# Router logits with tokens on partitions from one set of products, and a new order of work on every engine

### Which function is being tuned?

```
x = x + attn(layernorm(x)) ;  x = x + ffn(layernorm(x))
attn: scores = q @ k.T * 0.25 ; within a block of 32 keys on the diagonal, later keys are masked
      w = softmax over each block of keys ; only blocks at or before the query's own count
      out = sum over blocks of w @ v, divided by (sum of w + 1e-6), then @ Wo.T
ffn:  logits = hs @ router_gate.T                      # 8 numbers per token
      the two experts with the largest probabilities, their probabilities divided by their sum
      h = up * silu(gate), with gate and up from hs @ expert_gate_up[e] ; out = h @ expert_down[e]
```

### Which lines change?

`rt` now takes the tokens as stationary operand: for each half of the batch (128 tokens) and each of the four pairs of high or low half of the features, the 128 columns of `x2_h` or `x2_l` are loaded as weights and the 16 columns of the router's parts are moved through. Eight products with 16 moving columns stand where four with 256 stood, and the result has tokens on partitions, with two sets of 8 numbers for each half. `lS`, `lparts`, `lt` and the table `add_parts` go. DVE adds the two sets itself: it copies one to `logit`, and adds the other to it from PSUM. All five lists are written anew.

```diff
-            nc.scalar.copy(lparts[:, :], bank[0:2 * NE, 0:S]).then_inc(drained["rt"], 1)
...
-                    dve.wait_ge(ready["lt"], b + 1)
-                    nc.vector.tensor_copy(logit[:, :, :], bank_of("lt", b)[:, 0:TT * NE].rearrange("p (t e) -> p t e", t=TT))\
-                        .then_inc(drained["lt"], 1)
-                    dve.wait_ge(drained["lt"], b + 1)
+                    both = bank_of("rt", b)[:, 0:TT * 2 * NE].rearrange("p (t a e) -> p t a e", t=TT, a=2)
+                    dve.wait_ge(ready["rt"], b + 1)
+                    nc.vector.tensor_copy(logit[:, :, :], both[:, :, 0, :]).then_inc(half_logit, 1)
+                    dve.wait_ge(half_logit, b + 1)
+                    nc.vector.tensor_tensor(logit[:, :, :], both[:, :, 1, :], logit[:, :, :], ALU.add).then_inc(drained["rt"], 1)
+                    dve.wait_ge(drained["rt"], b + 1)
...
-                    for n in range(2 * KT):
-                        last = pe.matmul(bank[0:2 * NE, 0:S], wr_parts[:, n // 2, :, :].rearrange("p a e -> p (a e)"),
-                                         (x2_h, x2_l)[n % 2][:, n // 2, :], start=(n == 0), stop=(n == 2 * KT - 1))
+                    for t in range(TT):
+                        for n in range(2 * KT):
+                            last = pe.matmul(bank[:, 2 * NE * t:2 * NE * (t + 1)], (x2_h, x2_l)[n % 2][:, n // 2, P * t:P * (t + 1)],
+                                             wr_parts[:, n // 2, :, :].rearrange("p a e -> p (a e)"),
+                                             start=(n == 0), stop=(n == 2 * KT - 1))
                     last.then_inc(ready["rt"], 1)
-                if stage == "lt":
-
-                    pe.wait_ge(drained["rt"], b + 1)
-                    for t in range(TT):
-                        last = pe.matmul(bank[:, NE * t:NE * (t + 1)], lparts[:, P * t:P * (t + 1)], add_parts,
-                                         start=True, stop=True)
-                    last.then_inc(ready["lt"], 1)
...
-    "PV:0.3@4 B:0.7@56 PV:0.4@1 PV:0.5@2 PV:0.6@7 PV:0.7@4 v:2@3 xT:3@0 oT:0@1 A:2.0@56 A:2.1@27 A:2.2@43 A:2.3@56 "
...
+    "PV:0.3@4 PV:0.4@5 PV:0.5@6 PV:0.6@1 B:0.7@27 B:1.0@43 B:1.1@05 PV:0.7@6 v:2@2 PV:1.0@7 PV:1.1@1 oT:0@4 xT:3@3 "
+    "B:1.2@05 B:1.3@62 wo:0@7 q:3@1 k:3@4 A:2.0@05 A:2.1@36 A:2.2@27 A:2.3@14 x2T:0@0 PV:1.2@5 PV:1.3@3 B:1.4@62 "
```

More of the change, by code:

```diff
@@ L100 @@
 C_BEFORE = C_NORM + TT
-C_ADD = C_BEFORE + NE * NE
-C_IOTA = C_ADD + NE
+C_IOTA = C_BEFORE + NE * NE
 C_BASE = C_IOTA + MAP_W
@@ L157 @@
     "A:1.7@27 B:0.0@03 B:0.1@45 B:0.2@61 PV:0.0@2 PV:0.1@7 PV:0.2@0 mT:1@3 B:0.3@45 B:0.4@61 B:0.5@27 B:0.6@30 "
[27 rows of a table removed]
[27 rows of a table added]
 )
-PRODUCTS = ("oT", "wo", "xT", "q", "k", "x2T", "rt", "lt", "mT", "v", "cn", "tT", "gu", "hT", "dn")
+PRODUCTS = ("oT", "wo", "xT", "q", "k", "x2T", "rt", "mT", "v", "cn", "tT", "gu", "hT", "dn")
 def units(text):
@@ L243, in preln_block_attention_moe @@
         norm = cst[:, C_NORM:C_NORM + TT]
-        before = cst[:, C_BEFORE:C_ADD].rearrange("p (a b) -> p a b", a=NE)
-        add_parts = cst[0:2 * NE, C_ADD:C_ADD + NE]
+        before = cst[:, C_BEFORE:C_IOTA].rearrange("p (a b) -> p a b", a=NE)
         iota = cst[:, C_IOTA:C_IOTA + MAP_W]
@@ L278, in preln_block_attention_moe @@
         x2_h, x2_l = (sb(f"x2_{n}", [P, KT, S], F32R) for n in "hl")
-        lparts = sb("lparts", [2 * NE, S], F32)
         logit = sb("logit", [P, TT, NE], F32)
@@ L349, in preln_block_attention_moe @@
         halved, quartered = sem("halved"), sem("quartered")
+        half_logit = sem("half_logit")
         lmax_done, ldiff_done, lexp_done = sem("lmax_done"), sem("ldiff_done"), sem("lexp_done")
@@ L556, in _ @@
                             .then_inc(exp_done, 1)
-                if stage == "lS":
-                    bank = bank_of("rt", b)
-                    act.wait_ge(ready["rt"], b + 1)
-                    wait(act, ready["lt"], b)
-                    nc.scalar.copy(lparts[:, :], bank[0:2 * NE, 0:S]).then_inc(drained["rt"], 1)
                 if stage == "top":
@@ L1137, in constants @@
     e = np.arange(NE)
-    c[:, C_BEFORE:C_ADD] = (e[None, :] < e[:, None]).reshape(-1)[None, :]
-    c[0:2 * NE, C_ADD:C_ADD + NE] = np.arange(2 * NE)[:, None] % NE == e[None, :]
+    c[:, C_BEFORE:C_IOTA] = (e[None, :] < e[:, None]).reshape(-1)[None, :]
     c[:, C_IOTA:C_IOTA + MAP_W] = np.arange(MAP_W)[None, :]
```

### What did one profiled run look like?

One profiled execution on the slowest core, in us unless ns is written; L12 is line 12 of the kernel. 1 busy time (PEld: TensorE's weight loads), 2 busy tenths in 40 slices (PEclk: granted clock), 3 DMA queues, 4 the chain that ended last, 5 costly groups with the idle time before them and its releaser, 6 DMA issues.

```text
span 427.3 us, 9562 instructions
## 1 busy us (share of the span) xinstructions
PE 348.1 (81%) x3107; PEld 326.8 (76%) x3107; DVE 296.6 (69%) x757; ACT 178.3 (42%) x377; POOL 205.1 (48%) x394
## 2 busy tenths in 40 slices
PE   1655579689996969988998999889879898778970
PEld 0655469679996969887997999789779887768960
DVE  1421987578774678976887985889756876757993
ACT  4244117625661134353543436326445445353320
POOL 5442156608872252886654298605341831453333
PEclk9987869979997698998998999999989999999996
DMA  8269963992585381293289259213486155664423
GB/s 187 74 138 208 147 163 119 156 282 67 141 128 100 60 114 39 87 184 90 72 147 309 78 143 169 76 38 124 142 287 215 51 168 166 180 198 155 129 82 112
DMA packets 51656, 59.00 MB, mean 138 GB/s; under 512 B 4696, under 2 KB 44632, under 8 KB 51416
## 3 DMA queue, kind: packets, MB, share of 16 engines
q1 hardware_dynamic: 48920, 51.04, 49.5%
q0 software_dynamic: 2688, 7.34, 5.7%
HBM read 30.58 MB, written 27.79 MB: 137 GB/s over the span
## 4 chain that ended last, share of the span: by engine, by line
PE 37%; DMA 23%; DVE 12%; POOL 10%; issue 9%; SPq 6%; ACT 2%; POOLq 0%; DVEq 0%; ACTq 0%
PE bank L935 14%; DMA KS<-parts_d 11%; PE bank L1045 8%; DMA back<-done_d,back_slot 5%; SPq L441 4%; POOL back L679 3%; DVE nmax L732 3%; PE bank L1009 3%; PE bank L1031 2%; DMA x<-x 2%; PE bank L1090 1%; POOL parts L630 1%; POOL oblk L648 1%; PE bank L1012 1%; DMA rows_d<-xn,slot 1%
## 5 line engine op out<-in xcount | busy, mean ns | idle before, releaser
L1045 PE MATMUL bank<-VB,PT 128*128 128x68 f32 x768 | 94.8, 281 | 0.0
L1045 PEld LDWEIGHTS bank<-VB,PT 128*128 128x128 f32 x768 | 92.1, 198 | 0.3
L732 DVE TENSOR_REDUCE nmax<-bank 128x12 f32<-128x384 f32 x128 | 62.8, 550 | 29.2 <-PE bank L1012 29.1
L555 ACT ACTIVATE PT<-bank 128x384 f32<-128x384 f32 x128 | 54.7, 493 | 47.7 <-PE bank L1034 24.4
L742 DVE TENSOR_TENSOR oblk<-bank,linv 128x384 f32<-128x384 f32 x64 | 54.2, 848 | 8.1 <-POOL o_sb L657 6.0
L648 POOL TENSOR_TENSOR oblk<-oblk 128x128 f32<-128x128 f32 x64 | 31.5, 492 | 45.5 <-DVE oblk L742 45.2
L1009 PE MATMUL bank<-KS,QS 96*128 96x256 bf16 x128 | 40.5, 316 | 14.9 <-DMA KS<-parts_d 14.9
L679 POOL DMA_INDIRECT back<-done_d,back_slot x28 | 26.7, 953 | 41.7 <-DVE x L926 19.5
L1031 PE MATMUL bank<-QS,KS 120*128 120x256 bf16 x128 | 36.0, 281 | 0.9 <-DMA QS<-max_d 0.9
L667 POOL DMA_INDIRECT rows_d<-xn,slot x28 | 27.7, 989 | 15.9 <-issue 8.2
L935 PE MATMUL bank<-xt_h,wqkv_h 128*128 128x256 f32 x64 | 23.0, 360 | 14.9 <-DVE xt_l L717 14.8
(11 more groups left out here) (167 smaller groups left out, 1032.7 us busy)
## 6 DMA issues: line engine op xcount, KB each, us to landing
parts_d<-parts SPq DMA_DIRECT2D x16, 384.0 KB, 3.3
KS<-parts_d SPq DMA_DIRECT2D x48, 128.0 KB, 6.8
rows_d<-wo_h SPq DMA_DIRECT2D x16, 384.0 KB, 4.1
raw<-rows_d SPq DMA_DIRECT2D x44, 128.0 KB
done_d<-y_sb SPq DMA_DIRECT2D x22, 256.0 KB, 2.9
QS<-parts_d SPq DMA_DIRECT2D x8, 384.0 KB, 5.3
x<-x SPq DMA_DIRECT2D x8, 256.0 KB, 6.6
QS<-parts_d SPq DMA_DIRECT2D x8, 256.0 KB, 7.3
```

What stands on the lines that cost most here:

```text
L555: nc.scalar.activation(PT[k % 2][:, h % 2, :], bank_of("B", b, k, h % 2)[:, 0:SC], ACT.Exp, scale=SCALE)\
L732: nc.vector.tensor_reduce(nmax[:, 0:NC_, h], bank_of("A", b, k, h % 2)[:, 0:SC] .rearrange("p (c s) -> p c s", s=BS), AX.X, ALU.max, negat ...
L1045: last = pe.matmul(o[:, dst:dst + PW], PT[k % 2][:, n, src:src + P], v[:, t, 2 * k + n, :], start=True, stop=True)
```

### How fast was the old version?

| | us |
|---|---|
| median of 3 runs (lowest, highest) | 429.24 (426.27, 431.43) |
| the profiled execution's own time | 429.05 |
| its span, from the first to the last instruction | 427.3 |
| PE busy | 348.1 (81%) |
| DVE busy | 296.6 (69%) |
| POOL busy | 205.1 (48%) |
| ACT busy | 178.3 (42%) |
| mean granted clock of TensorE, as a share of 2.4 GHz | 0.923 |

### What did the forecast say?

PE's work, stopped by waits for KS loads and slowed by the clock behind them, was taken as the bound. KS −17, router −1, DVE +3, SP +2.5, POOL +2 gave −10.5 us: 419 us, range 407 to 432.

### Did it help?

New time over old: 0.954, so faster.

The changed kernel takes 410.51 us (median of 4 runs, 407.84 to 417.46) where the kernel before takes 430.34 (4 runs, 426.27 to 434.45): a ratio of 0.954 with a 95% interval of 0.948 to 0.960, and 0.952 (0.945 to 0.958) when it was timed again on another chip. The forecast was 419 us, with 412 to 425 for its case and 407 to 432 as the whole range: the sign and the main mechanism were right, the gain nearly twice what was forecast.

A forecast was written before the change was run, and what follows sets the result against it.

The forecast's parts named there:

- router term: New `rt` on PE takes 0.90 us for eight products, replacing old `rt` and `lt` at 1.03 us a batch: −1 us.
- KS term: PE's first score products wait less for KS loads, as more work covers them; 9 of 26 us remain: −17 us.
- DVE term: From `A:2.0` to `cn:0`, DVE has 21.2 us of work, PE some 19.7; PE waits: +3 us, from 0 to 6.
- SP term: Spare-row stores and early tile loads on SP delay the stack loads for `A:3.0` and `A:7.0`: +2.5 us, from 0 to 7.5.
- POOL term: Five scatters hold POOL's queue 5.1 us each, stopping DVE at `o_sb`, then PE: +2 us.
- rival B: Scatter holds on POOL stop PE, with lost clock: over 1% slower, 437 us at 2.3 us per hold; chance 0.13.
- Rival A: The waits only move: DVE also paces batches 3 to 6, 431 us, or 426 if half of them; chance 0.20.
- Rival C: All covered: no new wait appears and the clock stays at 2.4 GHz through batches 2 to 4: 410 us; chance 0.08.
- The end: Seven gathers up to the last addition stay at 63 us, so an upstream shift reaches the end undiminished; nothing counted.
- the price of a wait in clock: Slow PE clock behind the first score products' KS waits: 0.8 us lost for each us of wait.

The follow-up runs named there:

- four chunks later: The changed kernel with weight chunks 11 to 14 cut later on DVE and ACT, behind the `rest` of batches 3 and 4: 404.64 us, ratio 0.945 to the kernel before.

### Why was the prediction right, and where its sizes were not?

**The router term (−1 us) holds in the trace.** 0.90 us for eight products was the value taken, from `PV`'s 0.112 each, against 0.50 and 0.54 for `rt` and `lt` before; its effect on the time is too small to be measured alone. What the sum did not hold is its tie to the order: without it the new lists lose 1.3% or more, in part at `lt:0` and `lt:4`, where they use up the work that used to hide the way over ACT. The text had named that cover ("what hides it today") and priced nothing.

**The KS term (−17 us) was somewhat too small.** The mechanism holds: covered at 2, 3 and 4, where 0.7 us had been left for batch 3; 3.81 us left at batch 5 where 2.9 were forecast, 1.56 at batch 6 where it was 1.4 (2.67 and 1.81 in the other profile of the changed kernel). By the earlier trace rows the waits of batches 2 to 4 and their clock cost 10.2 + 9.4 = 19.6 us. The table finds 7.4 + 10.1 and the 3.2 us of wait at `A:3.0`, 20.7 us, of which 1.3 are the wait at `oT:0`: the price was right. The prediction came to 17 because it spread the clock evenly over all waits, 0.8 us for each, while 9.4 of the 11.6 us lay behind those three. The 1.1 us of clock taken for batches 5 and 6 also fit the trace of before, 4.72 × 0.21 and 5.89 × 0.21:

```profile
190.00:198.00 8.00, 4.72 (x34) 4.13 (x33) 4.33 (x11) 3.73 (x7) 6.30 (x12) 0.79 0.67 151
224.00:232.00 8.00, 5.89 (x55) 5.22 (x54) 5.51 (x20) 4.14 (x8) 5.16 (x7) 0.79 1.04 279
```

There the KS waits did not shrink: 4.2 us together before, 5.4 and 4.5 in the two profiles since. That the two stretches still gained 2.2 us is not the cover's doing: PE's waits of before at `cn:1` (1.01 us) and `oT:3` (1.17 us) are gone.

**The DVE term (+3 us) had the right place and the wrong cause.** The same stretch gave back 8.1 + 3.2 = 11.3 us. About 7 of these are one wait of 2.78 us and the clock behind it (busy 4.00 us at 0.50 in each of two windows), and the wait hangs on a chunk of weights that lands 11 us after its issue. The prediction named those chunks ahead of the maxima, but only let DVE start 1.5 us late, and did not ask which PE units need the banks that `qS:3` and `kS:3` drain. The sign named for it, next to no idle time of DVE between `A:2.0` and `cn:0`, did not come: behind that wait DVE itself stood, for PE at half clock.

```profile
104.70 2.16 DVE L727 TENSOR_REDUCE nmax<-bank 128x12 f32<-128x384 f32 x4 [2.99 <-PE bank L1009]
```

The rest, some 4 us, is of the size that the sum of DVE's work gave. With four chunks later, where the clock stayed at 1.00, it is what remains: 7.1 us, against 3.0 in the kernel before without its wait at `A:3.0`.

**The SP term (+2.5 us) had the wrong sign.** `A:7.0` waits 1.37 us, as feared (in the other profile of the changed kernel it does not wait), and the spare rows cost nothing that can be measured. But the early loads of the first tiles are worth about 9 us as the lists now stand, and the stretch from 170 to 240 us of work gained 6.6. In the kernel before PE waits for tiles from `tT:0` on, up to 2.0 us at a time; now the first three are there when PE comes. The prediction counted what these loads push back and not what they bring forward.

**The POOL term (+2 us)** did not show: DVE's waits for `o_sb` rose from 6.0 to 8.2 us, and taking one scatter out of its place changed nothing that can be measured. In the changed profile no wait of PE ends with DVE's drain of a `PV` bank; `o_sb` itself holds PE for 1.1 us in two places. So rival B did not come about; moving the other four scatters was not tried. **Rival A** is half right in kind, not in size: a wait did move, to weight chunks, and moving two of them moved it again, to ACT. **Rival C** named 410 us, the time that came out, but not the way there: it asked that no new wait appears and the clock stays up through batches 2 to 4.

**What was luck.** By the table the DVE stretch cost 8 us more than forecast, the tile loads came out 9 us better (6.6 us gained in place of 2.5 lost), KS 2 to 4 us better, and batches 5 and 6 and POOL about 2 us each. That the time lies within the range of 407 to 432 us owes much to the first two errors cancelling: had the tile loads only cost what was feared, the change would have gained some 8 to 11 us, close to the forecast, with the DVE term still wrong.

**The end** carried the gain through, as said: the gathers run from 342.77 to 405.85, 63 us.

What stays open is the price of a wait in clock. It was taken at 0.8 us for each us; the runs show from nothing to some 2.8 us (below).

### What carries over to other kernels?

Where every engine runs a written list, a unit that waits for a transfer stops all that stands behind it: follow each such unit to the bank or tile that it frees and to the PE unit that needs it, before adding up anybody's busy time. Compare two orders by time lost against work done, not by sums of waits, since a wait and the slow clock behind it show in different places. Price what an earlier transfer brings forward as carefully as what it pushes back.

### What was not expected of the hardware?

The slow clock after a wait of PE differs much from case to case, and the length of the wait does not tell it. After 2.78 us at `A:2.3` the granted clock read 0.50 in both windows from 98 to 106 us, with PE busy all of that time; after 2.48 us there in the run with `A:4.0` early it read 0.50 to 0.54 from 96 to 110 us, 6.8 us lost. After 4.78 us at `A:4.0`, in that same run, it read 0.50 for 2 us and was back at 1.00 from 166 us. At `A:5.0`, 3.81 us of wait gave 0.58 from 183 to 190 us, and 2.80 us in the run with four chunks later left it at 1.00. After 1.56 us at `A:6.0` it never fell. The windows at `A:2.3` also have the DMA engines at a share of 1.0 and 291 to 384 GB/s, those at `A:4.0` near nothing; whether that matters was not tried, and the window at 220 us speaks against it, with the same traffic at full clock. What decides it stays open.
